# One block for the first layer and the attention, and output weights in four transfers

### What does this kernel compute?

```python
x = x + 0.5 * ffn(layernorm(x))            # x: (4, 1024, 512); ternary weights, hidden 2048
x = x + attention(layernorm(x))            # 32 query heads, 8 key heads, head size 16
x = x + 0.5 * ffn(layernorm(x))

def attention(x):                          # shapes cut
    Q, K, V = x @ Wq.T + bq, x @ Wk.T + bk, x @ Wv.T + bv
    Q, K = rope(Q, K)
    scores = einsum('bhqd,bhkd->bhqk', Q, repeat(K, 4)) / sqrt(16)
    return (softmax(scores) @ repeat(V, 4)).reshape(b, t, 512) @ Wo.T + bo
```

### What does the change do?

Both functions now define programs for the engines, and one block runs them one after the other, so no meeting stands between them. The PSUM banks of the first layer are freed before the attention takes its own, so the attention's banks are laid over the first layer's; the order in which they are allocated is chosen so that a use of a bank meets the right earlier use. TensorE does two query parts ahead of the last values, and waits on counters of the first layer where a bank is shared. The 1 MB of output weights is loaded in four transfers, one behind the maxima of each of the items 3 to 6, and no longer in one piece ahead of those of item 2.

```diff
-        block = ctx.enter_context(nc.Block())
-
-        @block.sync
-        def _(sp):
+        def sync_program(sp):
...
+        return sync_program, vector_program, scalar_program, gpsimd_program, tensor_program
...
-        score_ps = [bank(f"score_ps{r}", QB) for r in range(RING)]
-        max_ps = [bank(f"max_ps{r}", T) for r in range(2)]
+        first_sync, first_vector, first_scalar, first_gpsimd, first_tensor = first_layer_programs
+        max_ps = [bank("max_ps0", T)]
+        score_ps = [bank("score_ps1", QB), bank("score_ps2", QB)]
         out_ps = bank("out_ps", QB)
+        score_ps.insert(0, bank("score_ps0", QB))
+        max_ps.append(bank("max_ps1", T))
...
         @block.sync
         def _(sp):
+            first_sync(sp)
...
             heads.store(sp, third)
-            sp.dma_start(w_o, w_o_t.rearrange("(c p) f -> p c f", p=P)).then_inc(w_o_in, 16)
             store_max(2)
             heads.load_q(sp, q, JOBS[third][0])
             for w in range(2, ITEMS):
                 if w % 2 == 0:
                     move_out(w // 2 - 1)
                 if w + 1 < ITEMS:
                     store_max(w + 1)
+                if w - 2 < DC:
+                    sp.dma_start(w_o[:, w - 2, :], w_o_t[(w - 2) * P:(w - 1) * P, :]).then_inc(w_o_in, 16)
...
+            pe.wait_ge(projections.copied, NSUB)
+            for j, d in query_parts[:IN_GAP]:
+                query_part(j, d)
+            pe.wait_ge(projections.valued, 2)
             for i in LAST_VALUES:
                 projections.make_values(pe, i, values_ps)
-            for j, d in query_parts[:IN_GAP]:
-                query_part(j, d)
+            pe.wait_ge(projections.sines, JOB_K1 + 1)
+            pe.wait_ge(projections.biased, JOB_Q1 + 1)
```

More of the change, by code:

```diff
@@ L468, in first_layer @@
 def first_layer(nc, units, squares, square, neg_half, wt, rows, xn, src, ones, ident, hidden_range, balance, load_weights,
-                late, early, scratch, projections, heads, w_in, load_other_tables, q, k, load_anchors, v, ones_set):
+                late, early, scratch, projections, heads, w_in, load_other_tables, q, k, load_anchors, v, ones_set,
+                outer):
     src_t = src.rearrange("(t s p) d -> t p s d", s=SUB, p=P)
@@ L491, in sem @@
         def sem(n):
-            return ctx.enter_context(nc.semaphore(f"f1_{n}"))
+            return outer.enter_context(nc.semaphore(f"f1_{n}"))
         late, early, scratch = Carving(late), Carving(early), Carving(scratch)
@@ L629, in _, with vector_program @@
             heads.load_k(sp, k, 0)
-        @block.vector
-        def _(dve):
+        def vector_program(dve):
             def stats_of(s):
@@ L886, in _, with scalar_program @@
             projections.add_values_bias(dve, SUB, 2, values_ps)
-        @block.scalar
-        def _(act):
+        def scalar_program(act):
             def take_size(u):
@@ L986, in _, with gpsimd_program @@
             projections.add_bias(act, JOB_Q1, made_ps)
-        @block.gpsimd
-        def _(pool):
+        def gpsimd_program(pool):
             def inverse_root(out, in_, done):
@@ L1014, in _, with tensor_program @@
             projections.cosine(pool, JOB_K1)
-        @block.tensor
-        def _(pe):
+        def tensor_program(pe):
             def sum_groups(u):
@@ L1408, in attention @@
 def attention(nc, wt, projections, heads, anchored, q, k, v, ones_set, rows, xn, xt_hi, xt_lo, w_o_t, b_o, ident,
-              dst, ones, neg_half, hidden_range):
+              dst, ones, neg_half, hidden_range, first_layer_programs):
     with ExitStack() as ctx:
@@ L1563, in _ @@
         def _(pe):
+            first_tensor(pe)
             def maxima(m, half):
@@ L1615, in project @@
                 if c == 0 and s == 0:
-                    pe.wait_ge(w_o_in, 16)
+                    pe.wait_ge(w_o_in, DC * 16)
                     pe.wait_ge(maxed, ITEMS * MU)
@@ L1733, in _ @@
         def _(pool):
+            first_gpsimd(pool)
             def sine(j):
@@ L1788, in _ @@
         def _(act):
+            first_scalar(act)
             def copy_maxima(w):
@@ L1851, in _ @@
         def _(dve):
+            first_vector(dve)
             def maxima(m):
@@ L1993, in load_other_tables @@
                                  ).then_inc(projections.tables_in, 16)
-                first_layer(nc, units, squares, square[:], neg_half[:], wt, rows,
+                programs = first_layer(nc, units, squares, square[:], neg_half[:], wt, rows,
                             normed_rows.rearrange("p (s d) -> p s d", d=D), x, ones, ident, hidden, balance, load_weights,
                             late, early, scratch, projections, heads, w_in, load_other_tables, q, k,
-                            load_anchors, v, ones_set)
+                            load_anchors, v, ones_set, middle)
             attention(nc, wt, projections, heads, anchored, q, k, v, ones_set, rows, normed_own, xt_hi, xt_lo, w_o_t,
-                      b_o, ident, out, ones, neg_half[:], hidden)
+                      b_o, ident, out, ones, neg_half[:], hidden, programs)
 def rope_tables(half):
```

### Where does the old version spend its time?

The page is one execution under the profiler, slowest core; times in us unless marked ns, Lnnn a source line. Parts: engine busy times, 40 slices in busy tenths (PEclk is TensorE's granted clock), DMA queues, the critical chain, the costliest instruction groups (busy, mean ns, idle before and its releaser), DMA issues.

```text
span 542.5 us, 8794 instructions; the slowest of 8 cores (533.7 to 542.5 us)
## 1 busy us (share of the span) xinstructions
PE 506.5 (93%) x3266; PEld 211.4 (39%) x3266; DVE 401.4 (74%) x555; ACT 332.1 (61%) x652; POOL 76.6 (14%) x109
## 2 busy tenths in 40 slices
PE   4679999999999999998898999999999998999997
PEld 2334443444444454484222222222222236644443
DVE  5999998999998657434897899999999347333233
ACT  3777877878884302210387799899898554443331
POOL 2100000000000022112631210101002212222221
PEclk9869999999999999998999899999999999999999
DMA  7532355322301000127135000000000000000002
GB/s 210 137 97 77 89 137 175 95 80 78 82 18 40 0 2 0 48 65 134 42 101 125 21 22 2 21 21 11 12 21 16 7 18 3 2 0 1 0 1 77
DMA packets 19809, 28.28 MB, mean 52 GB/s; under 512 B 2484, under 2 KB 8756, under 8 KB 19764
## 3 DMA queue, kind: packets, MB, share of 16 engines
q1 hardware_dynamic: 19768, 27.73, 19.0%
HBM read 22.15 MB, written 3.41 MB: 47 GB/s over the span
## 4 chain that ended last, share of the span: by engine, by line
PE 38%; ACT 9%; DVE 3%; DMA 2%; issue 1%; SPq 0%; POOL 0%; ACTq 0%; DVEq 0%
PE at_score_ps L1266 10%; ACT at_probs L1824 8%; PE at_out_ps L1606 8%; PE at_score_ps L1594 8%; PE at_max_ps L1273 5%; PE at_max_ps L1618 2%; DVE at_neg_max L1859 2%; PE at_score_ps L322 2%; PE at_max_ps L1577 1%; DMA scratch<-at_max_parts 1%; PE at_out_ps L465 1%; DMA w_qkv<-late 1%; ACT late L1801 1%; PE at_score_ps L306 0%; PE at_out_ps L352 0%
## 5 line engine op out<-in xcount | busy, mean ns | idle before, releaser
L1859 DVE TENSOR_REDUCE at_neg_max<-at_max_ps 128x1 f32<-128x1024 f32 x128 | 148.9, 1217 | 16.8 <-PE at_max_ps L1577 15.5
L1824 ACT ACTIVATE at_probs<-at_score_ps 128x512 f32<-128x512 f32 x256 | 139.6, 595 | 30.7 <-PE at_score_ps L1594 26.1
L1594 PE MATMUL at_score_ps<-scratch 50*128 50x512 f16 x256 | 83.7, 388 | 7.7 <-ACT at_max_rows L1794 4.0
L1577 PE MATMUL at_max_ps<-scratch 48*128 48x512 f16 x256 | 80.7, 388 | 0.9 <-DVE at_neg_max L1859 0.9
L1606 PE MATMUL at_out_ps<-at_probs,v 128*32 128x256 f32 x1024 | 81.0, 396 | 0.4 <-ACT at_probs L1824 0.4
L1064 PE MATMUL f_gate_ps<-late,wt 128*128 128x512 f16 x256 | 62.9, 390 | 0.6 <-DVE late L667 0.4
L1064 PE MATMUL f_up_ps<-late,wt 128*128 128x512 f16 x256 | 61.2, 382 | 0.0
L1266 PE MATMUL at_score_ps<-scratch,wt 128*128 128x512 f16 (+1 forms) x320 | 58.7, 336 | 0.0
L1594 PEld LDWEIGHTS at_score_ps<-scratch 50*128 50x128 f16 x256 | 17.2, 93 | 70.1 <-ACT at_probs L1824 45.5
L1325 DVE SCALAR_TENSOR_TENSOR at_probs<-at_score_ps,hr_factor,at_probs 128x512 f32<-128x512 f32 (+1 forms) x20 | 12.9, 643 | 39.8 <-PE at_score_ps L1266 39.8
L1266 PEld LDWEIGHTS at_score_ps<-scratch,wt 128*128 128x128 bf16 x320 | 31.3, 98 | 26.1 <-issue 0.8
(11 more groups left out here) (175 smaller groups left out, 686.6 us busy)
## 6 DMA issues: line engine op xcount, KB each, us to landing
early<-units SPq DMA_DIRECT2D x48, 256.0 KB, 3.0
w_qkv<-w_qkv_t SPq DMA_DIRECT2D x1, 1536.0 KB, 8.4
q_rows<-late SPq DMA_DIRECT2D x12, 128.0 KB
scratch<-q_rows SPq DMA_DIRECT2D x16, 96.0 KB, 2.7
scratch<-k_rows SPq DMA_DIRECT2D x2, 672.0 KB, 10.5
rows<-x SPq DMA_DIRECT2D x4, 256.0 KB, 7.1
rows<-x SPq DMA_DIRECT2D x1, 1024.0 KB, 11.8
scratch<-at_max_parts SPq DMA_DIRECT2D x64, 1.0 KB
```

What stands on the lines that cost most here:

```text
L1577: done = nc.tensor.matmul(max_ps[m % 2][:, half * QB:(half + 1) * QB], queries(held, n, part)[:, first:first + P], k[held, n, half * QB:(h ...
L1594: nc.tensor.matmul(score_bank(use)[:], k[held, n, kc * P:(kc + 1) * P], queries(held, n, half), start=True, stop=True, tile_position=(held ...
L1824: nc.scalar.activation(held.rearrange("p h t -> p (h t)"), score_bank((w, unit))[:], ACT.Exp, scale=HD ** -0.5).then_inc(exps, 1)
L1859: nc.vector.tensor_reduce(neg_max[:, w % 2, column:column + 1], max_ps[m % 2][:], AX.X, ALU.max, negate=True).then_inc(maxed, 1)
```

### How fast was the old version?

| | |
|---|---|
| median of 3 runs | 543.79 us |
| lowest | 542.79 us |
| profiled execution | 544.73 us, span of the slowest core (core 5) 542.5 us |
| spans of the 8 cores | 535.3, 536.5, 533.7, 537.9, 535.0, 542.5, 533.7, 539.1 us |
| mean granted TensorE clock of the cores | 0.990, 0.987, 0.990, 0.980, 0.994, 0.977, 0.990, 0.980 |
| busy on core 5 | TensorE 506.5 us (93%), VectorE 401.4 (74%), ScalarE 332.1 (61%), GpSimd 76.6 (14%) |
| VectorE's 128 row maxima | 148.9 us busy, 16.8 us idle ahead of them, 15.5 of it until TensorE's scores came |

### What happened to the run time?

The kernel now needs 1.4% less time.

The changed kernel took 536.68 us (median; 536.39 to 537.07), the kernel before 543.79 in the same comparison. The ratio is 0.986 with a 95% interval of 0.9832 to 0.9887: faster by 1.4%, about 7.6 us.

A forecast was written before the change was run, and what follows sets the result against it. VectorE's row of maxima paces the attention, delayed by the border meeting and the output weights' transfer. Gains of 2.6 and 4.0 make 6.6 us, 543.8 to 537.2; with other cores' floor 537.5 us, range 534.5 to 541.0.

The forecast's parts named there:

- 2.6 us at the border: Between first layer and attention: removing the meeting gains 1.86 us of gap plus 1.7 of clock, less 1.0 for keys.
- 4.0 for the output weights: Around item 2: the 1 MB ahead of its maxima loses 1.8 + 2.2 = 4.0 us, all of which should come back.
- The meeting of the engines: At the border TensorE idles 1.86 us, held by the end of the block, not by old work; SyncE arrives last.
- the shared bank: After the border: two query parts and the last values cover VectorE's bias addition, so the bank costs no wait.
- The clock: Behind the border gap the granted clock averages 0.68 until 252.00, costing about 1.7 us against full speed.
- the allowance of 1 us for the keys to land: At the first maxima: keys issued until about 246.5 still have to land, 1 us taken off the border gain.
- near 247.7 us: The time at which TensorE would reach the first maxima once the meeting is removed.
- the yardstick: VectorE's pace in the later stretch, 18.57 us of work in 19.5, used to size the weights' loss of 4.0 us.
- the cut into four: Output weights in four transfers, each behind an item's maxima, have a whole item to land; all 4.0 us return.
- a floor a little below: Other cores start from a lower span and lose less, limiting the gain; 537.5 us said instead of 537.2.
- The other side: At the border: keys land late, TensorE idles longer, its clock falls, maxima start later; 546 us, 0.02 slower by over 2%.

### Why was the prediction right, and where its steps missed?

**The main cause.** Most of the gain comes from where the output weights are loaded. In one piece ahead of item 2's maxima, they held back the small transfers of these maxima, for which that item's scores wait. With the weights alone moved behind later maxima, in four transfers, the kernel took 538.38 us against 543.62, a ratio of 0.9913, about 4.7 us; the joined block alone gave 541.47 us, a ratio of 0.9963, about 2.0 us. Together the change gave 0.986; the product of the parts is 0.9876, inside its interval of 0.9832 to 0.9887.

**Time and direction.** 537.5 us with a range of 534.5 to 541.0 was forecast, and 536.68 measured. The time came out within 1 us, though both terms on core 5, the slowest of before, were too small: 2.6 us at the border and 4.0 for the output weights make 6.6, against 3.76 + 4.68 = 8.44 measured on it. The closeness is in part luck: core 5 now ends at 532.4 us, but core 0 ends later, at 535.0, and that took back what core 5 had gained beyond the forecast.

**The meeting of the engines.** The forecast said that nothing of the old work holds TensorE at the border and that SyncE, which waits there for the stored keys, arrives last. That held. With SyncE's first key load moved behind the meeting, the gap of 1.6 to 2.0 us was 0.79 on all eight cores; how the 0.79 divides between the meeting itself and VectorE's bias addition no run separated. In the changed kernel TensorE goes on without a gap and does two query parts while VectorE adds a bias, so the shared bank cost no wait, as forecast.

**The clock.** The forecast gave 1.7 us to a granted clock of 0.68 behind the gap, and the changed kernel has 1.00 there. On core 1 of the kernel with only the weights changed, 16 matmuls took 3.61 us behind a gap of 2.03 us and 1.95 us before it. The Trainium skill, "TensorE: Matmul & The Clock Gate", Part 1, names two levels, 1.2 and 2.4 GHz, and says that idleness brings the lower one; the trace of core 1 agrees, with nearly twice the time behind the gap. A gap of that length does not always do it: gaps of 1.94 to 2.00 us on cores 3, 5 and 7 of that execution cost no such fall, and their border, from the last values of the first layer to the first maxima, took 7.6 us. What decides between the two stays open, and the 1.7 us holds only for an execution in which the clock falls.

**The wait for keys.** The step that missed its size on core 5 is the allowance of 1 us for the keys to land: core 5 did not wait for them, and its border fell by 3.8 us instead of 2.6. The forecast had TensorE reach the first maxima near 247.7 us, but that does not follow from its own terms: they started at 252.08 before, and less a gap of 1.86 and a clock loss of 1.7 that is 248.5. Keys issued until 246.5 then have 2.0 us to land, and in the changed kernel core 5's took 2.2, so next to no wait was left. On cores 0, 2, 4 and 6 the allowance was right, with waits of 0.99 to 1.40 us, and since their clock had not fallen before, their border fell by only 0.5 to 0.9.

**The output weights.** The forecast said that 1 MB in the queue ahead of item 2's maxima makes that item wait, and put 4.0 us on it. The mechanism held; the size on core 5 was 4.7 us, by the casts of the maxima, whose steps from item 2 to 3 and from 3 to 4 fell from 12.89 and 11.28 to 9.76 and 9.73. The step that failed was the yardstick: VectorE's pace of 18.57 in 19.5 us, taken from later items, is too low around item 2, where the undisturbed VectorE was busy for 11.83 of 12 us. The busy time that VectorE lacked in the two windows of before, 284 to 296 and 296 to 315.5 us, is then 2.2 + 2.2 = 4.4; the last 0.3 us stay unexplained.

The forecast took the loss of both windows together, and the second has a cause of its own, the clock that falls behind the wait. Three traced kernels had the 1 MB ahead of item 2's maxima (before, with the block joined, and with the keys loaded behind the meeting). On nine of their 24 cores the granted clock averaged 0.64 to 0.81 from 290 to 308 us, and on these the step from item 3 to 4 took 11.28 to 12.59 us; the other 15 had 1.00 and 9.72, even where the step from item 2 to 3 had been up to 11.59.
The forecast saw use in the cut into four; the place alone does it for the steps. One transfer of 1 MB behind the maxima of item 3 left every step from item 2 to item 14 at 9.8 us or below, and that kernel took 537.33 us, with an interval that overlaps that of the change. "DMA: Bandwidth & Descriptors" of the Trainium skill, section "Queues, rings and completion order", says that each DMA engine takes the descriptors of a ring in their order; the trace agrees, as the maxima's last piece of 1 KB took 4.87 us behind the 1 MB in the kernel with only the block joined. There the 1 MB was issued 2.0 us ahead of the maxima and took 8.0 us, so that it landed about 1 us before that last piece.

**The slowest core.** The forecast subtracted core 5's gain from the total and let the other cores set a floor a little below. The size of that floor was not worked out. Core 0 sets the end of the profiled execution now, at 535.0 us: it came to the border 2.8 us later than in the profile before, by differences ahead of the border whose cause no run shows, and waited 1.40 us for keys. Of core 5's 10.1 us, about 1.8 came from its earlier arrival at the border and are not put down to the change.

**The other side.** The warning was that a longer idleness while the keys land would bring the clock down again and end near 546 us. Key waits reached 1.40 us with the change, and 1.74 on one core with only the block joined, and none was followed by a lower clock: it is 1.00 from 244 to 254 us on all cores of both.

### What carries over to other kernels?

Ahead of a small transfer that the next step waits for, look at what stands in the same queue; a large load needed much later belongs behind it, and moving it alone was enough here, without cutting it up. Count the wait and the clock behind it as two costs, as the second came only on some cores. Where blocks end, find the engine that arrives last: here it was the DMA issuer, waiting for a transfer that no other engine needed at that point. With many cores, measure a change between two events on each core, since the slowest core of one execution may owe its place to something ahead of the change.

### What did the runs show that I had not expected?

Which cores wait for their keys follows which core of a pair (0 and 1, 2 and 3, and so on) comes later. With the change, cores 0, 2, 4 and 6 started their last values of the first layer 1.5 to 1.9 us after cores 1, 3, 5 and 7, each counted from its own first instruction, and waited 0.99 to 1.40 us; their partners did not wait. With the weights in one piece behind item 3's maxima, core 3 came 2.9 us after core 2, and core 3 waited 1.37 us while core 2 did not. TensorE's wait as the timeline of core 0 of the changed kernel has it:

```profile
249.92 0.61 PE L1581 MATMUL at_max_ps<-scratch 48*128 48x512 f16 x4 [1.40 <-DMA scratch<-k_rows]
```

The first keys (two loads of 96 KB) landed in 3.1 to 3.7 us on cores 0, 2, 4 and 6 and in 2.1 or 2.2 us on their partners. The Trainium skill, "HBM Reference", section "Specifications (TRN2)", says that two cores share the bandwidth of one memory domain. The pairs fit that, but no run here separated it from another shared part, and the cause stays open.
